# GpSimd takes one of four pieces of the final sum in a two-layer block with experts

## What was changed

Pieces 1 and 2 are cut at row 7 instead of row 8: the pieces now have 4, 3, 5 and 4 rows. The final addition of piece 1 moves to GpSimd, which does it behind its last scatter; VectorE does pieces 0, 2 and 3. Each piece has its own semaphore for its store. The additions into `based_on` stay on VectorE, all four, with the new sizes; so do the loads and stores.

```diff
-    PIECES = ((0, 4), (4, 8), (8, 12), (12, NT))
+    PIECES = ((0, 4), (4, 7), (7, 12), (12, NT))
+    BY_DVE, BY_POOL = (0, 2, 3), (1,)
...
-        based_ready, final_ready, out_stored = sem("based_ready"), sem("final_ready"), sem("out_stored")
+        based_ready, out_stored = sem("based_ready"), sem("out_stored")
+        final_ready = [sem(f"final_ready{m}") for m in range(len(PIECES))]
...
         def store_out(eng, n):
             lo, hi = PIECES[n]
-            eng.wait_ge(final_ready, n + 1)
+            eng.wait_ge(final_ready[n], 1)
             eng.dma_start(out_own[:, lo:hi, :], final[:, lo:hi, :]).then_inc(out_stored, 16)
...
             by_expert(send)(pool, SPARSE)
+            for n in BY_POOL:
+                lo, hi = PIECES[n]
+                pool.wait_ge(upper_loaded[n], 16)
+                pool.wait_ge(based_ready, n + 1)
+                pool.tensor_tensor(final[:, lo:hi], based_on[:, lo:hi], picked[:, 1, lo:hi], ALU.add)\
+                    .then_inc(final_ready[n], 1)
...
-            for n, (lo, hi) in enumerate(PIECES):
+            for n in BY_DVE:
+                lo, hi = PIECES[n]
                 dve.wait_ge(upper_loaded[n], 16)
                 dve.wait_ge(based_ready, n + 1)
                 dve.tensor_tensor(final[:, lo:hi], based_on[:, lo:hi], picked[:, 1, lo:hi], ALU.add)\
-                    .then_inc(final_ready, 1)
+                    .then_inc(final_ready[n], 1)
```

## The computation

```python
x = x + attn(layernorm(x), w0, w1, w2)          # chunks of 64 tokens, a decay carried from chunk to chunk
probs = softmax(layernorm(x) @ router_w + router_b)
topk_p, topk_i = top_k(probs, 2)                # 8 experts, 2 for each token
topk_p = topk_p / topk_p.sum(-1)
# at most cap = 640 tokens for each expert
eo = gelu(buf @ we1 + b1) @ we2 + b2            # for each expert
x = x + sum over both experts of a token (eo * topk_p)
```

## The kernel as it stood

| what | value |
|---|---|
| time, median of 3 runs | 141.77 us |
| profiled execution, its own time | 141.78 us |
| its span | 140.2 us |
| VectorE busy | 95.7 us (68%) |
| GpSimd busy | 84.2 us (60%) |
| TensorE busy | 114.9 us (82%) |
| last scatter issued by GpSimd | 128.39 us into the span |
| four additions into `based_on` | from 128.21 us, 2.5 us from the first's start to the last's end |
| four additions into `final` | from 134.03 us, 3.09 us from the first's start to the last's end |
| DMA engines busy, slice from 133.2 to 136.7 us | 0.9 |

### One profiled run, no edit

One profiled execution on the slowest core, in us unless ns is written; L12 is line 12 of the kernel. 1 busy time (PEld: TensorE's weight loads), 2 busy tenths in 40 slices (PEclk: granted clock), 3 DMA queues, 4 the chain that ended last, 5 costly groups with the idle time before them and its releaser, 6 DMA issues. The chain is left out here.

```text
span 140.2 us, 3204 instructions
## 1 busy us (share of the span) xinstructions
PE 114.9 (82%) x877; PEld 100.5 (72%) x879; DVE 95.7 (68%) x433; ACT 67.4 (48%) x199; POOL 84.2 (60%) x119
## 2 busy tenths in 40 slices
PE   6988799999999989999999999799988999710000
PEld 2277789898989989785889788699977999500000
DVE  0479798776868685856589757977777676724361
ACT  3053477958686673848524255364645556400000
POOL 5582745086767677677876007677787778778000
PEclk9999999999999999999999999999999999995555
DMA  1699999953131313033311523577595685139395
GB/s 35 214 231 310 399 232 323 415 236 112 52 116 41 119 40 135 19 135 119 136 60 39 134 83 120 142 186 195 182 239 154 174 224 221 51 73 307 96 318 205
DMA packets 16693, 23.20 MB, mean 166 GB/s; under 512 B 2288, under 2 KB 10250, under 8 KB 16550
## 3 DMA queue, kind: packets, MB, share of 16 engines
q1 hardware_dynamic: 13958, 18.00, 41.9%
q0 software_dynamic: 2144, 3.99, 8.6%
q10 hardware_dynamic: 576, 1.05, 2.1%
HBM read 9.98 MB, written 13.52 MB: 168 GB/s over the span
## 5 line engine op out<-in xcount | busy, mean ns | idle before, releaser
L540 POOL DMA_INDIRECT chosen<-result,dst x35 | 34.6, 988 | 18.6 <-issue 14.6
L476 POOL DMA_INDIRECT slots<-rows,slot_i x32 | 31.7, 991 | 14.1 <-issue 8.5
L664 ACT ACTIVATE hidden<-gu,b1T 128x128 f32<-128x128 f32 x70 | 21.9, 364 | 22.7 <-PE gu L1211 22.5
L1211 PE MATMUL gu<-xsT,we_sb 128*128 128x128 f32 x140 | 22.8, 287 | 3.0 <-DVE xsT L948 2.8
L1211 PEld LDWEIGHTS gu<-xsT,we_sb 128*128 128x128 f32 x140 | 18.2, 191 | 5.9 <-DVE xsT L948 4.7
L1220 PE MATMUL outp<-we_sb,hidden 128*128 128x128 f32 x140 | 21.7, 278 | 0.2
L1220 PEld LDWEIGHTS outp<-we_sb,hidden 128*128 128x128 f32 x140 | 18.4, 192 | 0.9 <-ACT hidden L664 0.6
L1043 PE MATMUL gu<-xnT_high,w_high 128*128 128x256 f32 x56 | 17.4, 310 | 0.0
L1053 PE MATMUL outp<-w_sb,prod 128*128 128x128 f32 x128 | 16.1, 279 | 0.0
L1044 PE MATMUL gu<-xnT_rest,w_high 128*128 128x256 f32 x56 | 15.8, 282 | 0.0
L1045 PE MATMUL gu<-xnT_high,w_rest 128*128 128x256 f32 x56 | 15.8, 281 | 0.0
(11 more groups left out here) (145 smaller groups left out, 209.4 us busy)
## 6 DMA issues: line engine op xcount, KB each, us to landing
slots<-blank SPq DMA_DIRECT2D x1, 2640.0 KB, 9.3
rows_kept<-rows SPq DMA_DIRECT2D x8, 264.0 KB, 2.3
chosen<-zeros SPq DMA_DIRECT2D x1, 2048.0 KB, 11.2
xs<-slots SPq DMA_DIRECT2D x6, 330.0 KB, 3.2
we_sb<-in_L_ffn_w_dram SPq DMA_DIRECT2D x14, 128.0 KB
picked<-chosen SPq DMA_DIRECT2D x6, 256.0 KB, 3.7
x_rows<-x_all SPq DMA_DIRECT2D x4, 256.0 KB, 3.5
x_own<-x_rows SPq DMA_DIRECT2D x1, 1024.0 KB, 5.5
```

The costliest lines, as they stand in the source:

```text
L476: pool.indirect_dma_start(slots, bass.IndirectOffsetOnAxis(ap=slot_i[:, c, n:n + 1], axis=0), rows[:, c % NR, n // TOP, n % TOP, :], None, ...
L540: pool.indirect_dma_start(chosen, bass.IndirectOffsetOnAxis(ap=dst[:, q, j:j + 1], axis=0), result[:, q, j, :], None, bounds_check=T * TOP ...
L664: act.activation(hidden[:, f, block], hid_ps[:, NEF * ((q + j) % 2) + f, 0:P], ACT.Gelu, bias=b1T[:, bass.ds(NEF * (e + 1) + f, 1)]).then_ ...
L1211: pe.matmul(hid_ps[:, NEF * ((q + j) % 2) + f, 0:P], we1_sb[:, q, f * P:(f + 1) * P], xsT[:, j * P:(j + 1) * P], start=True, stop=True).th ...
```

## Forecast, written ahead of the run

The prediction took transfers, not additions, to bound the kernel where the change acts. It summed 0 + 0.05 us, and perhaps 0.05 us of draining, to 141.77 + 0.05 = 141.82 us, with a range of 141.45 to 142.2 us.

## Measured

New time over old: 1.0084, so slower.

The changed kernel is slower: ratio 1.0084 to the kernel before, 95% interval 1.0051 to 1.0117, which is 142.1 x 0.0084 = 1.2 us (0.7 to 1.7 us).

What follows compares the result with a forecast made beforehand.

Steps and rivals of the forecast that it cites:

- The loads of the final sum, and not VectorE's additions: At the final additions, transfers bound the kernel; the last addition begins 0.02 us after its piece landed at 136.41 us.
- GpSimd's addition: Final addition of piece 1, three token rows on GpSimd: 0.86 us by estimate, its store going out near 135.6 us.
- VectorE's addition of 5 rows: The third final addition: 0.87 us at most, beginning at about 135.6 us as before and ending near 136.45 us.
- The landing of the last store: At the kernel's end: store issued at 137.2 us, 2.6 to 2.8 us to land, making the span's end, 140.2 us.
- the landing of piece 1: Loaded piece that GpSimd adds: lands at about 134.7 us, so its store leaves near 135.6 us, as before.
- A slip of the last addition by 0.02 to 0.05 us: VectorE's last final addition may start that much later, because the third, now five rows, ends near 136.45 us.
- 0.05 us of draining at the DMA engines: Behind the stores: perhaps 0.05 us more, as the third store leaves 0.15 us later and carries a quarter more.
- The way to a slower end that the prediction named: GpSimd needs 1.5 us or more, both middle stores leave late, backlog drains behind the last: about 0.45 us, 142.2 us.

Runs made afterwards that it cites:

- second trace of the change: The changed kernel run once more without an edit, on another occasion beside the kernel before: ratio 1.0104 (1.0005 to 1.0204), median 144.04 us.
- both traces with a memset: The kernel before, with GpSimd setting one column behind the upper half's last load (ratio 1.0169) or, in another kernel, behind its first load (ratio 1.0018).

## Afterwards

### Why the prediction was wrong

The measured outcome is a kernel 0.84% slower (0.51 to 1.17%), 1.2 us. The prediction had 141.82 us, +0.05 us, with 142.2 us as its upper end; 0.84% on 141.77 us is 143.0 us. The main cause of the slowdown is shown: GpSimd closes the kernel with a DRAIN that ends 5.5 us after its last work, and the change moves that work from 129.75 us, 7.5 us ahead of the last store's issue, to 137.33 us, 1.3 us ahead of it (second trace of the change, SyncE done at 141.7 us, the DRAIN ended at 142.9 us). Where, in the kernel before, GpSimd only set one column (0.10 us) behind the last load, the wait at the end grew from 0.2 to 2.1 us and the kernel was 1.7% slower (0.6 to 2.8%); where it only waited there, the wait at the end was 2.5 us and the kernel 1.45% slower (0.8 to 2.1%). With the same addition of 3 rows on GpSimd right behind its last scatter instead, the ratio was 1.0003 (0.9967 to 1.0038).

- The loads of the final sum, and not VectorE's additions, were said to set when the last store goes out: right for the kernel before, and only in part for the new pieces. In the first trace of the change the last addition begins 0.02 us after its load landed. In a second trace, with the new cuts alone, and with GpSimd's addition moved early, it began only when VectorE's addition of 5 rows (0.82 to 0.84 us) was over. That addition had been expected to begin at 135.6 us, as before; it began at 136.00 us with the cuts alone and at 135.95 us with the early addition.
- The landing of the last store was said to make the end of the span: this is the step that failed. It took the last store for the only thing that the end waits for. The last store and GpSimd's DRAIN are two arms, and in all eight traces the span ends 0.2 to 0.3 us after the later one. Before, the store's arm was 4.6 us longer (SyncE done at 139.9 us, DRAIN ended at 135.3 us), so the other didn't show in the chain of waits. The change moved GpSimd's last work by 5.9 us: the landing of piece 1, at 134.7 us by the prediction's own estimate, and 0.99 us of addition give 135.7 us; 135.7 + 5.5 = 141.2 us is 1.3 us behind 139.9 us. The 1.2 us measured are close to that, and the closing wait of the change was 1.0 and 1.2 us longer than before in its two traces. The two rows for it, the DRAIN and the last scatter, stood in the trace of the kernel before.
- GpSimd's addition was put at 0.86 us; it took 0.99 us, VectorE's of the same size took 0.56 us in the kernel with the cuts alone, so GpSimd's took 1.8 times as long. The Trainium skill, GPSIMD Engine Reference, section 3.1, has a two-input addition of 2,048 elements on GpSimd at 1.96 times VectorE's time. These traces show 1.8 times at 384 elements. The 0.13 us by which the prediction was short decide nothing.
- A slip of the last addition by 0.02 to 0.05 us, and 0.05 us of draining at the DMA engines: not resolved in the times. With the cuts alone the kernel took 1.0026 times the time before (0.9986 to 1.0065), which holds both 0 and 0.1 us.
- The way to a slower end that the prediction named, a GpSimd addition of 1.5 us that holds the middle stores back, was the right engine with the wrong mechanism: the duration of the work hardly counts, its place does. 0.10 us of work, or a wait alone, behind the last load cost about 2 us, and 1.01 us of work right behind the last scatter cost nothing measurable.
- That pieces of 3 and 5 rows load more slowly, a theory formed on the first trace of the change, fell: the last load took 4.64 us there, but 3.6 us in a second trace of the change and 3.7 us with the new cuts alone, where the load of 5 rows took 3.85 and 3.96 us. With the old sizes and GpSimd's wait behind the last load the last load took 4.35 us.

What stays open: what GpSimd does in these 5.5 us, and whether they would be shorter in a kernel in which it issues no scatters; neither was tried. A small cost of the uneven pieces, by VectorE's longer third addition or otherwise, is neither shown nor excluded.

### What to carry to other kernels

Before late work is moved to an engine that had finished early, look at what that engine still has to do after its last instruction: the end of this kernel waits for GpSimd's closing DRAIN too, which ended 5.5 us after GpSimd's last work, where VectorE's was over within 0.1 us of its last addition. Take the time at which GpSimd's work and queue end, add the time from there to its DRAIN's end, read from your own trace (5.5 us here), and compare it with the landing of the last store. In this kernel what lay earlier cost nothing measurable, and what lay later cost about its excess, even as a wait with no work behind it. Small help from GpSimd belongs ahead of that point. The early addition of 3 rows cost nothing there, but it gained nothing either, as the additions hide under the transfers.

### What the runs showed of the hardware that wasn't expected

- GpSimd's closing DRAIN ends 5.5 to 5.6 us after its last work or the end of its queue in eight traces, whether the engine had just scattered, added, set a column or idled for 7 us. TensorE's is 0.755 us, VectorE's 0.73 to 0.84 us (it spans its last addition), ScalarE's 0.15 us, SyncE's 0.007 us.
- The chain of waits does not name it at its end: in the first trace of the change it ends with VectorE's last addition. SyncE's wait is put down to TensorE's queue, whose DRAIN was over more than 16 us before.
- Some executions lose time early on: in four of the eight traces the last scatter begins 1.4 to 3.7 us later than before. The windows from 6 to 12 us of the kernel before (us, PE, PEld, DVE, ACT and POOL busy, granted clock, DMA share, GB/s):

```profile
6.00:8.00 2.00, 1.32 (x5) 0.45 (x4) 0.91 (x3) 0.68 (x2) 1.62 (x12) 1.00 0.54 161
8.00:10.00 2.00, 2.00 (x10) 1.75 (x10) 1.97 (x11) 1.42 (x3) 1.58 (x8) 1.00 1.04 258
10.00:12.00 2.00, 1.50 (x8) 0.98 (x6) 1.67 (x5) 0.69 (x1) 1.28 (x1) 1.00 0.84 204
```

and of the second trace of the change:

```profile
6.00:8.00 2.00, 0.66 (x3) 0.45 (x4) 0.74 (x2) 0.67 (x2) 1.62 (x12) 0.99 0.55 156
8.00:10.00 2.00, 2.00 (x6) 1.55 (x6) 1.63 (x10) 0.97 (x3) 1.57 (x8) 0.50 0.94 263
10.00:12.00 2.00, 2.00 (x8) 1.65 (x7) 1.51 (x3) 0.46 (x1) 1.21 (x1) 0.66 0.82 203
```

In the second, TensorE was busy for 0.66 us of the 2 us ahead of the drop (1.32 us in the other; but the kernel with the new cuts alone had 0.70 us there and kept its clock), and from 8 us on the granted clock is 0.50 of full speed, the 1.2 GHz level, for a while; GpSimd's last scatter then begins at 129.79 us instead of 128.39 us. The first trace of the change and both traces with a memset have the same drop, and the kernel before had an execution with so low a mean clock too (0.929, 145.78 us beside a median of 142.05 us), so it isn't the change's doing alone. Whether the change makes it more frequent is open: a mean granted clock of 0.935 or less stands beside 5 of 15 executions of the change and 2 of the 33 of the kernel before that ran beside the experiments, and no run was made on it. The drop is why spans of different traces are not compared here, only the order of the last events within each.
